# Moving the product of 4-bit weight codes and block scales from GpSimd to DVE

## The edit

The GpSimd function `scale` and its calls go. The DVE function `scale`, which before served the four pieces of pair 0's gate and up weights, now makes all 96 pieces; it gets the wait that GpSimd's had, for the transpose that frees `w_row`, and each call stands right ahead of that piece's transpose (`turn`).

```diff
--- before.py
+++ after.py
@@ -309,18 +309,6 @@
                     in_offset=bass.IndirectOffsetOnAxis(ap=row[:, t:t + 1], axis=0)
                 ).then_inc(mix_gathered[t // 2], 16)
 
-            def scale(i, kind, c):
-                pool.wait_ge(codes_done, 3 * i + kind + 1)
-                pool.wait_ge(scale_done, 3 * i + kind + 1)
-
-                if piece(i, kind, c) >= 2:
-                    pool.wait_ge(w_col_done, piece(i, kind, c) - 1)
-                nc.gpsimd.tensor_tensor(
-                    w_row[:, c, :].rearrange("p (b i t) -> p t b i", t=2, i=HP),
-                    codes[:, :, c * 256:(c + 1) * 256].bitcast(F16).rearrange("p t (b i) -> p t b i", i=HP),
-                    scale_now[:, kind, c * 16:(c + 1) * 16].unsqueeze(1).unsqueeze(3).to_broadcast([P, 2, 16, HP]),
-                    ALU.mult).then_inc(w_row_done, 1)
-
             def sums(i, kind):
 
                 a1, a2 = (col(i, kind, c).rearrange("p (a k r) -> p k a r", k=KC, r=R) for c in range(2))
@@ -375,24 +363,16 @@
                 i = u // 2 + 1
                 if u == 0:
                     for c in range(2):
-                        scale(0, DOWN, c)
-                    for c in range(2):
                         down_lo(0, c)
                 if i < PAIRS and u % 2 == 0:
-                    scale(i, GATE, 0)
-                    scale(i, GATE, 1)
                     sums(i, GATE)
                     if u == 0:
                         for which in SPLIT:
                             hidden_lo(which)
                     weights_lo(i, GATE)
-                    scale(i, UP, 0)
-                    scale(i, UP, 1)
                 elif i < PAIRS:
                     sums(i, UP)
                     weights_lo(i, UP)
-                    scale(i, DOWN, 0)
-                    scale(i, DOWN, 1)
                     down_lo(i, 0)
                     down_lo(i, 1)
 
@@ -615,6 +595,9 @@
             def scale(i, kind, c):
                 dve.wait_ge(codes_done, 3 * i + kind + 1)
                 dve.wait_ge(scale_done, 3 * i + kind + 1)
+
+                if piece(i, kind, c) >= 2:
+                    dve.wait_ge(w_col_done, piece(i, kind, c) - 1)
                 nc.vector.tensor_tensor(
                     w_row[:, c, :].rearrange("p (b i t) -> p t b i", t=2, i=HP),
                     codes[:, :, c * 256:(c + 1) * 256].bitcast(F16).rearrange("p t (b i) -> p t b i", i=HP),
@@ -804,12 +787,15 @@
                 elif more and even:
                     shift(i, GATE, 0)
                 elif more:
+                    scale(i, UP, 0)
                     turn(i, UP, 0)
                 if u:
                     add_down(u - 1, 0)
                 sum_of(u, "U2", UP)
                 if u == 0:
+                    scale(0, DOWN, 0)
                     turn(0, DOWN, 0)
+                    scale(0, DOWN, 1)
                     turn(0, DOWN, 1)
                     shift(i, GATE, 0)
                     shift(i, GATE, 1)
@@ -817,6 +803,7 @@
                 elif more and even:
                     shift(i, GATE, 1)
                 elif more:
+                    scale(i, UP, 1)
                     turn(i, UP, 1)
                 if u:
                     add_down(u - 1, 1)
@@ -847,6 +834,7 @@
                     most_h(1)
                 sum_of(u, "C21", GATE)
                 if more and even:
+                    scale(i, GATE, 0)
                     turn(i, GATE, 0)
                 elif more:
                     mask(i, DOWN)
@@ -856,8 +844,10 @@
                 else:
                     h_across(1)
                 if more and even:
+                    scale(i, GATE, 1)
                     turn(i, GATE, 1)
                 elif more:
+                    scale(i, DOWN, 0)
                     turn(i, DOWN, 0)
                 inter_lo(u, C11)
                 if u == 0:
@@ -871,6 +861,7 @@
                 if more and even:
                     shift(i, UP, 1)
                 elif more:
+                    scale(i, DOWN, 1)
                     turn(i, DOWN, 1)
                 sum_of(u, "C12", UP)
                 inter(u, C12)
```

## The program it belongs to

```python
# x: [32, 64, 512] f32; weights: [200, 64, 64]; 4-bit codes with one scale per block of 32
xt = einsum('bct,bcd->bdt', x, weights[cond]).reshape(2048, 512)
Wg, Wu, Wd = (LUT[codes] * scales for each of gate, up [4096, 512] and down [512, 4096])
gate = xt @ Wg.T;  up = xt @ Wu.T
out = x + ((gelu(gate) * up) @ Wd.T).reshape(x.shape)
```

## Where the time went without the edit

| | us |
|---|---|
| time, median of 3 runs (lowest to highest) | 1020.85 (1020.69 to 1020.87) |
| the profiled execution | 1020.05 |
| its span in the trace | 1018.1 |
| PE busy | 956.6 (94%) |
| DVE busy | 808.4 (79%) |
| GpSimd (POOL) busy | 414.9 (41%) |
| ACT busy | 336.9 (33%) |
| granted clock of TensorE, mean | 0.98 of full speed |

### Its profile

How to read it: one execution, slowest core, us unless ns; L and a number is a source line. 1 busy time by engine, 2 the same in 40 slices (tenths; PEclk the granted TensorE clock), 3 DMA queues, 4 the chain that set the end, 5 groups by cost and what they waited for, 6 DMA issues and landing times.

```text
span 1018.1 us, 12574 instructions
## 1 busy us (share of the span) xinstructions
PE 956.6 (94%) x4364; PEld 445.0 (44%) x4364; DVE 808.4 (79%) x1188; ACT 336.9 (33%) x512; POOL 414.9 (41%) x370
## 2 busy tenths in 40 slices
PE   2594699999999999999999999999999999999998
PEld 2462244444444444444444444444444444444443
DVE  5977479878787979878787978878787988878666
ACT  0445233323333333423332333422333333423321
POOL 4522935435262525435162534425162534526100
PEclk9697899999999999999999999999999999999999
DMA  8120011101001011101001110101101110100003
GB/s 234 27 34 9 3 12 20 15 12 23 12 12 20 15 12 17 17 12 23 12 12 17 18 12 14 20 12 20 15 12 15 20 12 12 23 1 1 1 32 135
DMA packets 143870, 23.91 MB, mean 23 GB/s; under 512 B 139200, under 2 KB 139200, under 8 KB 143808
## 3 DMA queue, kind: packets, MB, share of 16 engines
q1 hardware_dynamic: 143120, 22.06, 12.4%
q10 hardware_dynamic: 432, 0.79, 0.3%
q0 software_dynamic: 256, 0.26, 0.2%
HBM read 18.89 MB, written 4.19 MB: 23 GB/s over the span
## 4 chain that ended last, share of the span: by engine, by line
PE 81%; DVE 10%; issue 4%; ACT 2%; POOL 2%; SPq 1%; DMA 0%; DVEq 0%; POOLq 0%
PE bank L913 27%; PE bank L915 26%; PE bank L914 26%; DVE w_col L639 2%; DVE part L733 2%; PE bank L905 1%; DVE acc L745 1%; POOL hidden L367 1%; ACT split L488 1%; DVE split L739 1%; DVE part L720 1%; DVE h_max L643 1%; SPq L262 1%; DMA scales<-L_ffn_gate_scales 0%; ACT h_full L543 0%
## 5 line engine op out<-in xcount | busy, mean ns | idle before, releaser
L913 PE MATMUL bank<-hidden,w_hi 128*128 128x512 f16 x896 | 342.5, 382 | 18.6 <-POOL hidden L367 13.7
L914 PE MATMUL bank<-hidden,w_hi 128*128 128x512 f16 x896 | 342.5, 382 | 0.0
L915 PE MATMUL bank<-hidden,w_lo 128*128 128x512 f16 x896 | 342.4, 382 | 0.0
L720 DVE TENSOR_TENSOR part<-bank,part 128x512 f32<-128x512 f32 x320 | 219.5, 686 | 68.7 <-PE bank L915 59.4
L745 DVE SCALAR_TENSOR_TENSOR acc<-bank,down_unit,acc 128x512 f32<-128x512 f32 x256 | 190.4, 744 | 95.8 <-PE bank L915 92.7
L913 PE MATMUL bank<-w_down,split 128*128 128x512 f16 x512 | 194.7, 380 | 11.6 <-DVE acc L745 11.6
L318 POOL TENSOR_TENSOR w_row<-codes,scale_now 128x512 f32<-128x512 f16 x92 | 99.9, 1106 | 258.6 <-DVE scale_now L613 258.6
L915 PE MATMUL bank<-w_down,split 128*128 128x512 f16 x512 | 194.6, 380 | 0.0
L914 PE MATMUL bank<-w_down,split 128*128 128x512 f16 x512 | 194.6, 380 | 0.0
L913 PEld LDWEIGHTS bank<-hidden,w_hi 128*128 128x128 f16 x896 | 88.7, 99 | 127.3 <-issue 23.9
L915 PEld LDWEIGHTS bank<-hidden,w_lo 128*128 128x128 f16 x896 | 88.3, 99 | 107.5 <-issue 3.3
(11 more groups left out here) (78 smaller groups left out, 722.9 us busy)
## 6 DMA issues: line engine op xcount, KB each, us to landing
acc<-x SPq DMA_DIRECT2D x8, 512.0 KB, 7.2
packed<-L_ffn_gate_W_packed SPq DMA_DIRECT2D x64, 64.0 KB, 2.0
packed<-L_ffn_up_W_packed SPq DMA_DIRECT2D x64, 64.0 KB
packed<-L_ffn_down_W_packed SPq DMA_DIRECT2D x64, 64.0 KB, 2.3
out<-acc SPq DMA_DIRECT2D x16, 256.0 KB, 2.0
scales<-L_ffn_gate_scales SPq DMA_DIRECT2D x64, 4.0 KB, 2.0
scales<-L_ffn_up_scales SPq DMA_DIRECT2D x64, 4.0 KB
scales<-L_ffn_down_scales SPq DMA_DIRECT2D x64, 4.0 KB, 2.2
```

The source lines that it names most:

```text
L720: nc.vector.tensor_tensor(part[:, kind, at, :], product_bank(kind, n), part[:, kind, other, :], ALU.add).then_inc(sum_done, 1)
L913: nc.tensor.matmul(ps, a_hi, b_hi, start=(opens and n == 0), stop=False, skip_group_check=True)
L914: nc.tensor.matmul(ps, a_hi, b_lo, start=False, stop=False, skip_group_check=True)
L915: made = nc.tensor.matmul(ps, a_lo, b_hi_for_lo, start=False, stop=(n == len(terms) - 1), skip_group_check=True)
```

## Measured

The kernel now needs 1.4% more time.

| | before | after |
|---|---|---|
| time, median of 4 runs (lowest to highest), us | 1020.77 (1020.68 to 1020.87) | 1034.78 (1032.83 to 1036.06) |
| ratio to before, 95% interval | | 1.0136 [1.0118, 1.0153] |
| the profiled execution, us; its span | 1020.05; 1018.1 | 1036.06; 1034.0 |
| busy in the span, us: PE, DVE, GpSimd | 956.6, 808.4, 414.9 | 957.4, 872.7, 328.9 |

The change costs 14.0 us; the execution that was profiled was the slowest of the four, with a span 15.9 us longer. PE has the same work to do, DVE 64.3 us more.

What follows compares the result with a forecast made beforehand. PE, busy 94% of the span, was taken to bound the kernel wherever it need not wait. To 1020.85 us came 17.9 for 14 pairs, 1 for odd units and 1 for the first unit: 1040.7 us, range 1030 to 1050.

Steps and rivals of the forecast that it cites:

- the mechanism: Even unit, add of down tile 5: both gate products land in DVE's unbroken run before it, lengthening PE's wait each pair.
- The rival: Follow-up experiments' alternative: DVE's whole added load of 64.3 us costs time wherever it stands; no chance given.
- the price of a pair: Two gate pieces at 0.77 us, 1.54 us, less idle 0.26 us: 1.28 us in each of 14 regular pairs, 17.9 us.
- The odd unit: Its four pieces per pair should mostly fall into DVE's idle time; 1 us allowed for them in all.
- The start: The crowded first unit; 1 us of loss allowed for it.
- relief from GpSimd: DVE beside lighter GpSimd regains more than 1.28 us per pair, removing the 0.37 us waits: 1015.7 us; chance of faster 0.04.

## Afterwards

### Why the prediction came out right, and where its sum was off

The forecast was 1040.7 us, within 1030 to 1050; the kernel took 1034.78 us, against 1020.77 before. The direction and the mechanism held, and the loss of 19.9 us was sized too high; it is 14.0 us.

- **Main cause, shown.** The two gate products of each pair stand on DVE in an unbroken run of work that ends for PE with the add of down tile 5, and PE may not start down tile 7, two tiles on, before that add has freed the PSUM bank that the two share. PE's wait there grew from 0.37 to 1.48 us in each of 14 regular pairs, 15.5 us. With the gate products alone on DVE the kernel took 1036.94 us, against 1019.97 us for the kernel before, run beside it; with the gate products alone put back on GpSimd it took 1018.11 us.
- **It is the place, not the load.** With all products on DVE but the gate's two moved up, to a stretch where DVE waits for PE anyway, the kernel took 1018.26 us, with 869.8 us of DVE busy against 872.7 us for the change. The rival, that the 64.3 us of added DVE work cost time in proportion, is out.
- **Step that failed: the price of a pair.** The prediction charged 2 x 0.77 us for the two products of a pair and took off the 0.26 us that DVE stood idle before the add of down tile 4, 1.28 us; the wait grew by 1.11 us. (By its own terms, 0.69 us of product and 0.10 us of gap, a piece is 0.79 us and not 0.77; that would have made 18.5 us over the pairs instead of 17.9, a little further off.) The 0.77 us had a gap of 0.10 us between a product and the transpose that reads it, borrowed from two other dependent operations. The trace after shows the transpose 0.72 us behind the start of the product (513.18 to 513.90). And an idle gap hides more than its length: two DVE operations that wait for nothing overlap in the records by some 0.08 us, so that the add of tile 4 came 0.96 us behind the start of the operation ahead of it before (507.08 to 508.04), and 0.63 us after (514.91 to 515.54); 0.33 us was absorbed, not 0.26. 2 x 0.72 - 0.33 = 1.11 us, the measured number. Over 14 pairs this makes 15.5 us instead of 17.9. The operation ahead of that add in the kernel before:

```profile
507.08 0.70 DVE L728 SCALAR_TENSOR_TENSOR first<-first,inter_unit,bank 128x512 f32<-128x512 f32 x1
```

- **The odd unit.** The 1 us allowed for the up and down products was 0: between 150 and 950 us PE has 14 waits for an add, one a pair, all in the even units, before and after; and with the up and down products on DVE and the gate's on GpSimd these waits were 5.3 us in all, against 5.2 before the change.
- **The start.** The other 1 us, for the crowded first unit, had two sides. PE's waits for the second half's low parts from GpSimd went from 13.7 to 15.0 us, since two products delay the factor that they need by 1.3 us (88.03 against 86.73 us in the traces). But the up pieces of pair 1 no longer wait 9.81 us for GpSimd, and a wait of 6.4 us there became two of 4.6 us together. The sum of these is -0.5 us. The two profiled executions do not show it as a gain: PE leaves its first regular wait at 171.28 against 169.68 us, 0.5 us more than the growth of that one wait explains, and it was busy 0.8 us longer over the span (957.4 against 956.6), with a mean granted clock of 0.85 of full speed in the first 150 us against 0.86. Where the two gate products did not delay that factor, the start did gain: with them back on GpSimd, or moved up on DVE, the 13.7 us stayed, the 6.4 us fell to 5.0 and 5.3 us, and the kernel took 1018.11 and 1018.26 us, 1.9 and 1.7 us less than the 1019.97 us of the kernel before, clear of the noise. The pairs' 15.5 us and the -0.5 us make 15.0; the 1 us that is left to 14.0 is smaller than the scatter of the changed kernel's runs (1032.83 to 1036.06 us) and stays open.
- **The other side that was named, relief from GpSimd, did not come.** The prediction saw one way to a faster kernel: DVE operations take longer beside GpSimd, and a GpSimd with less work might give that time back. The stretched operation beside GpSimd's sums stayed as it was, 1.12 us after against 1.11 us before for the same product of gate and up, because the sums start when the second transpose ends and so move along with DVE's work. Over the whole span the products of that line even took longer, 99.6 us against 92.5. GpSimd after the change:

```profile
518.09 1.08 POOL L322 TENSOR_TENSOR w_sum<-w_col 128x256 f32<-128x256 f32 x1 [21.45 <-DVE w_col L622]
519.14 0.72 POOL L323 TENSOR_TENSOR w_sum<-w_col 128x256 f32<-128x256 f32 x1
519.82 1.18 POOL L325 TENSOR_TENSOR w_sum<-w_sum,w_col 128x256 f32<-128x256 f32 x1
```

The first sum starts 0.07 us after the second transpose has ended (516.92 + 1.10), and the three run until 521.00, beside the DVE operation of 1.12 us at 519.29. The page "SBUF — State Buffer" of the Trainium skill says in "Who interferes with whom" that a DVE instruction with two SBUF inputs contends with a GpSimd instruction that reads SBUF. The trace agrees: that operation has two inputs in SBUF and takes 0.75 us with GpSimd idle (at 548.67 us of the same trace).

### What to carry to other kernels

An engine that is idle for a fifth of the time has no room everywhere: look for the last stretch without idle time ahead of something that the bottleneck waits for, and price added work only there. The same operations moved to where the engine already waits for the bottleneck cost nothing here (1018.26 us, where the kernel before took 1019.97; in front of their transposes they cost 14.0), so "which engine" and "at which place in its list" are two decisions. Where added work meets a short idle gap, count from start to start of the operations on either side, not by the gap alone.

### What the runs showed of the hardware

A product of codes and scales that takes 0.68 us on DVE took up to 2.34 us in the second unit of the kernel after the change, beside GpSimd's low parts. First DVE, then GpSimd:

```profile
115.66 2.34 DVE L601 TENSOR_TENSOR w_row<-codes,scale_now 128x512 f32<-128x512 f16 x1
118.04 1.12 DVE L622 STREAM_TRANSPOSE w_col<-w_row 128x512 f32<-128x512 f32 x1
```

```profile
110.69 6.76 POOL L355 TENSOR_TENSOR hidden<-h_full,hidden 128x1024 f16<-128x1024 f32 x3
117.42 1.60 POOL L333 TENSOR_TENSOR w_lo<-w_col,w_hi 128x512 f16<-128x512 f32 x1
...
124.96 1.15 POOL L333 TENSOR_TENSOR w_lo<-w_col,w_hi 128x512 f16<-128x512 f32 x1
```

The third of GpSimd's operations ends at 117.45 us and the product 0.55 us later, at 118.00, so most of its usual 0.68 us lies behind the end of that operation. GpSimd was not done then: its next operation, from 117.42 us, took 1.60 us, against 1.15 us for the same operation at 124.96 us with DVE idle. Both engines lost time to the overlap. In the regular pairs all products keep to 0.67 to 0.70 us. In the pair at 513 to 552 us GpSimd is idle beside five of the six; the sixth, the second down piece, starts 0.01 us after an operation of GpSimd, and there GpSimd's operation is the one that gets longer, 1.70 us against 1.15 us for the same operation before the change (at 542.42 us):

```profile
551.39 0.68 DVE L601 TENSOR_TENSOR w_row<-codes,scale_now 128x512 f32<-128x512 f16 x1
```

```profile
551.38 1.70 POOL L347 TENSOR_TENSOR w_down<-w_col,w_down 128x512 f16<-128x512 f32 x1 [9.94 <-ACT w_down L435]
```

So GpSimd, which gave away products of 99.9 us, is busy only 86.0 us less (328.9 against 414.9); on the waits of PE in the regular pairs this had no effect.

A transpose that reads what the product ahead of it wrote starts about 0.04 us after that one's end (513.18 + 0.68 to 513.90), and the product of gate and up behind its sum 0.10 us after (518.51 + 0.68 to 519.29); an operation that does not depend on the one ahead starts 0.08 us before that one's end (the product at 513.18, ahead of it a sum of 0.69 us from 512.57). The difference for a product and its transpose, 0.12 us, is what made two products side by side cheaper: from the start of the first to the start of the next operation they took 1.21 us, and two products each ahead of its transpose 1.44 us.
